# The front of a decoder layer with one product matrix of Wq and Wk and late norms, bv added by VectorE

## What was changed

- The scores no longer come from q and k. The program forms `wqk` = Wk^T (Wq less its row means) once, so that k' = ctx wqk + bias stands in `kT`, and the scores are x k'^T, scaled by the token's 1/std on ScalarE behind the product (`scaled`), plus the part of bq by a second small product (`sb_ps`), added by VectorE (`score`). The router works likewise: its weights are centred, the logits come from the unnormalised `xres`, and the gates take 1/std at the end; `xn` is made late and only for the scatter.
- ctx and Wv come from DRAM in transposed layout, and x in both layouts, so the transposes of xh and ctx and their copies out of PSUM are gone. proj_b is added to both copies of x (`xres` and `xT`).
- v: the matmul that put bv into PSUM (L888) is gone; VectorE adds `bv_t` as it copies v out of PSUM, where ScalarE copied it.
- The pipeline has 4 stages (11 steps), and three of the four turns of group 0's pieces (`STEP_TURNS`) share steps with it. The tables of group 0 are made in the step of quad 4 and no longer in that of quad 5. The order of instructions in a step and of the loads changes.

```diff
-STAGES = 5
-STEP_TURNS = 2
+STAGES = 4
+STEP_TURNS = 3
...
             load_x(0)
-            load_ctx(0)
-
-            sp.wait_ge(bias_in, 32)
-            sp.wait_ge(wsm_in, 64)
+            load_T(0)
             load_x(1)
+            load_T(1)
             load_x(2)
-            load_ctx(1)
-            load_x(3)
-            load_ctx(2)
+            load_T(2)
             sp.wait_ge(fills, 1)
...
             pad(0)
+            load_x(3)
+            load_T(3)
...
# ScalarE
+            def add_proj_bias_T(q):
+                act.wait_ge(xT_in_sem[load_of(X_LOADS, q)], 16)
+                cols = slice(q * TQ * P, (q + 1) * TQ * P)
+                act.activation(xT[:, cols], xT[:, cols], ACT.Identity, bias=projb_c[:, :]).then_inc(x1T_done, 1)
...
-                    act.activation(v[:, :, 0:D], pV[:, :].rearrange("p (t d) -> p t d", t=TQ), ACT.Copy).then_inc(v_done, 1)
...
+                if p is not None:
+                    act.wait_ge(score_ps, p + 1)
+                    act.wait_ge(rstd_done, i + 1)
+                    wait(act, score_done, p)
+                    for j in range(TQ):
+                        t = p * TQ + j
+                        last = act.activation(scaled[:, j, :], sc_ps[:, j, :], ACT.Copy, scale=rstd[:, 0, t:t + 1])
+                    last.then_inc(scaled_done, 1)
...
# VectorE
                 if b is not None:
-                    dve.wait_ge(score_ps, b + 1)
-                    dve.tensor_reduce(smax[:, :], sc_ps, AX.X, ALU.max).then_inc(smax_done, 1)
+                    dve.wait_ge(scaled_done, b + 1)
+                    dve.tensor_tensor(score[:, :, :], scaled[:, :, :], sb_ps, ALU.add).then_inc(score_done, 1)
+                    dve.wait_ge(score_done, b + 1)
+                    dve.tensor_reduce(smax[:, :], score[:, :, :], AX.X, ALU.max).then_inc(smax_done, 1)
...
-                if a is not None:
-                    dve.wait_ge(nmr_done, i + 1)
-                    wait(dve, xhT_ps, a)
-                    for j in range(TQ):
-                        last = dve.tensor_scalar(xh[:, j, :], xres[:, a * TQ + j, :], rstd[:, 0, j:j + 1],
-                                                 nmr[:, 0, j:j + 1], ALU.mult, ALU.add)
-                    last.then_inc(xh_done, 1)
...
+                if p is not None:
+                    if p == 0:
+                        dve.wait_ge(bv_in, 16)
+                    dve.wait_ge(v_ps, p + 1)
+                    wait(dve, pv_ps, p)
+                    dve.tensor_tensor(v[:, :, 0:D], pV[:, :].rearrange("p (t d) -> p t d", t=TQ),
+                                      bv_t[:, :].unsqueeze(1).to_broadcast([P, TQ, D]), ALU.add).then_inc(v_done, 1)
                 piece(chunks_T, 0, r, 1)
                 if d == GQ:
                     chunk_ends(0)
-                if d == GQ + 1:
                     chunk_tables(0)
...
# TensorE
+            pe.matmul(pR[:, 0:D], wk_raw[:, :], wq_c[:, :], start=True, stop=True)
+            pe.matmul(pR[:, D:D + 1], wq_c[:, :], bk_c[:, :], start=True, stop=True)
+            pe.matmul(pR[:, D + 1:D + 1 + S], wk_raw[:, :], bq_c[:, 0:1].to_broadcast([P, S]), start=True, stop=True)
...
+                if c is not None:
+                    pe.wait_ge(x2_done, c + 1)
+                    wait(pe, xnT_done, c)
+                    transposes(pN, xres[:, tiles(c), :]).then_inc(xnT_ps, 1)
+                if p is not None:
+                    pe.wait_ge(ctx_sem[load_of(X_LOADS, p)], 16)
+                    wait(pe, kT_done, p)
+                    pe.matmul(pCK[:, :], wqk, ctxT[:, cols(p)], start=True, stop=True).then_inc(k_ps, 1)
...
+                    for j in range(TQ):
+                        t = p * TQ + j
+                        last = pe.matmul(pV[:, j * D:(j + 1) * D], ctxT[:, t * P:(t + 1) * P], wvT[:, :],
+                                         start=True, stop=True)
+                    last.then_inc(v_ps, 1)
                 piece(turn_chunks, 0, r, 0)
-                if p is not None:
-                    pe.wait_ge(xh_done, p + 1)
-                    wait(pe, qT_done, p)
-                    transposes(pXQ, xh).then_inc(xhT_ps, 1)
-                    pe.wait_ge(ctx_sem[load_of(CTX_LOADS, p)], 16)
-                    wait(pe, kT_done, p)
-                    transposes(pCK, ctx_all[:, tiles(p), :]).then_inc(ctxT_ps, 1)
-                    pe.wait_ge(xhT_done, p + 1)
-                    pe.matmul(pXQ[:, :], w_T[:, 0, :], xhT[:, :], start=True, stop=True).then_inc(q_ps, 1)
...
+                            pe.matmul(sb_ps[h * S:(h + 1) * S, j, :], bq_cols, ctxT[:, col:col + SK], start=True, stop=True)
...
-                    pe.matmul(pV[:, :], ones_f[0:1, :], bv_row[0:1, :].unsqueeze(1).to_broadcast([1, TQ, D]),
-                              start=True, stop=False)
```

More of the change, by code:

```diff
@@ L102, in decoder_layer @@
         eps_c = sb("eps_c", [P, 1])
-        w_raw = sb("w_raw", [P, 3, D])
+        wq_raw = sb("wq_raw", [P, D])
+        wk_raw = sb("wk_raw", [P, D])
+        wvT = sb("wvT", [P, D])
         r_raw = sb("r_raw", [E, D])
-        w_T = sb("w_T", [P, 3, D])
-        r_T = sb("r_T", [P, E])
+        wq_mean = sb("wq_mean", [P, 1])
+        r_mean = sb("r_mean", [E, 1])
+        wq_c = sb("wq_c", [P, D])
+        r_cen = sb("r_cen", [E, D])
+        prep = sb("prep", [P, D + 1 + S + E])
+        wqk = prep[:, 0:D]
+        k_bias = prep[:, D:D + 1]
+        bq_cols = prep[:, D + 1:D + 1 + S]
+        r_T = prep[:, D + 1 + S:D + 1 + S + E]
         W_all = sb("W_all", [P, E * D])
         xres = sb("xres", [P, NT, D])
-        ctx_all = sb("ctx_all", [P, NT, D])
+        xT = sb("xT", [P, T])
+        ctxT = sb("ctxT", [P, T])
         stats = sb("stats", [P, 2, TQ, 6])
@@ L131, in decoder_layer @@
         smax = sb("smax", [P, TQ])
+        scaled = sb("scaled", [P, TQ, SK])
+        score = sb("score", [P, TQ, SK])
         sdiff = sb("sdiff", [P, TQ, SK])
@@ L212, in decoder_layer @@
         x_in = [sem(f"x_in{n}") for n in range(len(X_LOADS))]
-        ctx_sem = [sem(f"ctx_in{n}") for n in range(len(CTX_LOADS))]
-        wsm_in, bias_in, wex_in = sem("wsm_in"), sem("bias_in"), sem("wex_in")
+        ctx_sem = [sem(f"ctx_in{n}") for n in range(len(X_LOADS))]
+        xT_in_sem = [sem(f"xT_in{n}") for n in range(len(X_LOADS))]
+        wqk_in, wv_in, r_in, wex_in = sem("wqk_in"), sem("wv_in"), sem("r_in"), sem("wex_in")
+        bias_in, projbc_in = sem("bias_in"), sem("projbc_in")
         projb_in, bv_in = sem("projb_in"), sem("bv_in")
@@ L439, in put @@
                 act.dma_start(y_v[g][:, ds(m * LC + s % 2 * E, LC), :], yc[s][:, :, :]).then_inc(y_out[s], 16)
-            for i, a, p, b, c, d, r in steps():
+            for i, p, b, c, d, r in steps():
                 lo, hi = norm_blocks(i)
+                now = slice(i * TQ, (i + 1) * TQ)
                 if p is not None:
[L444 to L451, removed]
+                    act.wait_ge(k_ps, p + 1)
+                    wait(act, score_ps, p)
+                    act.activation(kT[:, :], pCK[:, :], ACT.Identity, bias=k_bias).then_inc(kT_done, 1)
                 if b is not None:
@@ L458, in _ @@
                     last.then_inc(prob_done, 1)
-                if p is not None:
-                    act.wait_ge(ctxT_ps, p + 1)
-                    wait(act, v_ps, p)
-                    act.activation(ctxT[:, :], pCK[:, :], ACT.Copy).then_inc(ctxT_done, 1)
+                if lo < hi:
+                    act.wait_ge(mv_done, i + 1)
+                    act.activation(lnv[:, lo:hi, :], mv[:, lo:hi, :, 1], ACT.Ln, bias=eps_c[:, :]).then_inc(lnv_done, 1)
+                    act.wait_ge(lnv_done, i + 1)
+                    act.activation(r0[:, lo:hi, :], lnv[:, lo:hi, :], ACT.Exp, scale=-0.5).then_inc(r0_done, 1)
+                if c is not None:
+                    act.wait_ge(xnT_ps, c + 1)
+                    act.activation(xnT[:, :], pN[:, :], ACT.Copy).then_inc(xnT_done, 1)
+                piece(put, 0, r, 0)
                 if b is not None:
@@ L493, in _ @@
                     act.activation(logit[:, tiles(c), :], lg_ps, ACT.Copy).then_inc(logit_done, 1)
+                piece(put, 0, r, 1)
+                if p is not None:
[6 more added lines that the diff above has]
+                    last.then_inc(scaled_done, 1)
+                if i + 1 < NQ:
+                    add_proj_bias_T(i + 1)
+                piece(put, 0, r, 2)
+                if c is not None:
+                    act.wait_ge(nmr_done, c + 1)
+                    for j in range(TQ):
+                        t = c * TQ + j
+                        last = act.activation(xn[:, t, :], xres[:, t, :], ACT.Identity,
+                                              bias=nmr[:, j:j + 1], scale=rstd[:, 1, i * TQ + j:i * TQ + j + 1])
+                    last.then_inc(xn_done, 1)
                 piece(put, 0, r, 3)
@@ L504, in _ @@
         def _(dve):
-            dve.wait_ge(consts, 1)
+            dve.wait_ge(wqk_in, 32)
```

(129 more changed lines are left out.)

170 lines of the change are left out of this document (75 added, 95 removed).

## The computation

```python
x = x + linear_attention(layernorm(x))     # one block of 64 tokens: leaves proj_b alone
# cross attention over ctx (64 x 64 x 128)
q = layernorm(x) @ Wq.T + bq
k = ctx @ Wk.T + bk
v = ctx @ Wv.T + bv
x = x + softmax(q @ k.T / sqrt(128)) @ v
# mixture of 32 experts, the two best of each token
xn = layernorm(x)
logits = xn @ router_w.T
rw = softmax(logits); vals, idx = top_k(rw, 2)
x = x + sum over the two experts e of a token: vals * (xn @ expert_w[e])
```

## The kernel as it stood

| | |
|---|---|
| time of the profiled execution | 226.38 us |
| its span | 224.6 us |
| busy PE / DVE / ACT / POOL | 138.2 / 131.3 / 80.4 / 126.3 us |
| first and last `ridx` (L722) start at | 44.0 and 114.2 us |
| scatters (L399), x64 | 62.8 us busy, 60.7 us idle before them |
| gathers (L410), x64 | 60.6 us busy, 28.8 us idle before them |
| last gather of the chain starts at | 214.27 us |
| HBM read and written | 19.15 and 18.87 MB |

### Its profile

How to read it: one execution, slowest core, us unless ns; L and a number is a source line. 1 busy time by engine, 2 the same in 40 slices (tenths; PEclk the granted TensorE clock), 3 DMA queues, 4 the chain that set the end, 5 groups by cost and what they waited for, 6 DMA issues and landing times.

```text
span 224.6 us, 3774 instructions
## 1 busy us (share of the span) xinstructions
PE 138.2 (62%) x1008; PEld 106.8 (48%) x1009; DVE 131.3 (58%) x586; ACT 80.4 (36%) x170; POOL 126.3 (56%) x147
## 2 busy tenths in 40 slices
PE   0199989999999997799978944987970000000000
PEld 0156646667675745689877933986860000000000
DVE  0686768899897578866878495242467422222230
ACT  1255486686849294516322421232340000000000
POOL 5000000077777777777777505777777777777740
PEclk9999999999999999557999995699998555555555
DMA  4599999611111113169999786899998343332311
GB/s 129 141 293 292 292 291 298 187 37 61 50 52 55 47 61 93 57 171 266 294 301 332 238 237 189 223 300 335 328 248 239 81 105 79 73 93 58 93 47 47
DMA packets 59076, 38.26 MB, mean 170 GB/s; under 512 B 4497, under 2 KB 55218, under 8 KB 59058
## 3 DMA queue, kind: packets, MB, share of 16 engines
q1 hardware_dynamic: 37152, 20.98, 34.2%
q10 hardware_dynamic: 17810, 8.67, 13.2%
q0 software_dynamic: 4096, 8.40, 12.9%
HBM read 19.15 MB, written 18.87 MB: 169 GB/s over the span
## 4 chain that ended last, share of the span: by engine, by line
PE 42%; POOL 26%; issue 12%; DMA 6%; ACT 5%; DVE 4%; ACTq 1%; SPq 1%; POOLq 1%; DVEq 0%
POOL yg L410 26%; PE pV L811 4%; PE pPT L811 4%; PE pCK L852 4%; PE pXQ L843 4%; PE pXQ L773 3%; PE pV L891 3%; PE pR L915 3%; PE pV L888 3%; PE pO L858 3%; PE pPT L773 2%; PE pCK L773 2%; DMA r_raw<-in_L_ffn_router_w 2%; DMA yrows<-yc 2%; ACT xnT L485 2%
## 5 line engine op out<-in xcount | busy, mean ns | idle before, releaser
L399 POOL DMA_INDIRECT xrows<-xn,ridx x64 | 62.8, 981 | 60.7 <-DVE ridx L722 41.5
L410 POOL DMA_INDIRECT yg<-yrows,yidx x64 | 60.6, 946 | 28.8 <-issue 19.2
L757 DVE SCALAR_TENSOR_TENSOR xres<-yg,gate,xres 128x128 f32<-128x128 f32 x64 | 18.0, 346 | 35.3 <-DMA yg<-yrows,yidx 34.9
L811 PE MATMUL pPT<-W_all,xcT 128*128 x128 | 19.1, 295 | 4.8 <-issue 4.2
L811 PE MATMUL pV<-W_all,xcT 128*128 128x128 f32 (+1 forms) x128 | 19.3, 299 | 3.1 <-DVE xcT L613 3.1
L613 DVE COPY xcT<-pXQ 128x512 f32<-128x512 f32 x16 | 11.1, 692 | 15.5 <-PE pXQ L773 15.4
L811 PEld LDWEIGHTS pPT<-W_all,xcT 128*128 128x128 f32 x128 | 16.5, 202 | 7.3 <-issue 7.3
L811 PEld LDWEIGHTS pV<-W_all,xcT 128*128 128x128 f32 x128 | 17.5, 212 | 4.3 <-issue 2.9
L436 ACT ACTIVATE yc<-pV 128x512 f32<-128x512 f32 x16 | 9.6, 597 | 23.0 <-PE pV L811 22.9
L436 ACT ACTIVATE yc<-pPT 128x512 f32<-128x512 f32 x16 | 9.6, 598 | 20.1 <-PE pPT L811 20.1
L613 DVE COPY xcT<-pCK 128x512 f32<-128x512 f32 x16 | 11.0, 689 | 9.6 <-PE pCK L773 9.3
(11 more groups left out here) (125 smaller groups left out, 264.9 us busy)
## 6 DMA issues: line engine op xcount, KB each, us to landing
yrows<-yc ACTq DMA_DIRECT2D x32, 256.0 KB, 4.3
xrows<-zeros SPq DMA_DIRECT2D x2, 2048.0 KB, 18.7
xc<-xrows SPq DMA_DIRECT2D x16, 256.0 KB, 4.0
xc<-xrows SPq DMA_DIRECT2D x64, 64.0 KB
out<-xres SPq DMA_DIRECT2D x8, 256.0 KB, 2.4
xres<-in_x SPq DMA_DIRECT2D x2, 768.0 KB, 6.3
xrows<-xn,ridx POOLq DMA_INDIRECT x64, 2.2
yg<-yrows,yidx POOLq DMA_INDIRECT x64, 2.6
```

Source lines behind the costliest of these rows:

```text
L399: pool.indirect_dma_start(xrows[q // GQ], bass.IndirectOffsetOnAxis(ap=ridx[:, t, k:k + 1], axis=0), xn[:, t, :], None).then_inc(scat[q // ...
L410: pool.indirect_dma_start(yg[:, t, k, :], None, yrows[g], bass.IndirectOffsetOnAxis(ap=yidx[:, t, k:k + 1], axis=0)).then_inc(yg_in[q][k], 16)
L757: last = dve.scalar_tensor_tensor(xres[:, t, :], yg[:, t, k, :], gate[:, t, k:k + 1], xres[:, t, :], ALU.mult, ALU.add)
L811: last = pe.matmul(pY[s % 2][:, j * D:(j + 1) * D], xcT[s % 2][:, j * P:(j + 1) * P], W_all[:, ds(cols[j], D)], start=True, stop=True)
```

## Expected

The first ridx and group 0's last store, which releases the gathers, were taken to bound the kernel: 226.9 less 14 for earlier gathers, plus 1 for group 1's pieces holding them, gives 214 us, within 206 to 221.

## Timing with the edit

Run time went up by 13.4%.

The change made the kernel slower: 258.45 us (median of 4 runs, 255.42 to 260.26) against 226.97 us before; the ratio is 1.134, 95% interval 1.124 to 1.145. Medians take all runs, ratios and intervals the fast ones alone, and the profiled execution of the kernel after, 260.26 us, is the slowest of its four, so small differences between traces prove little. The profiled execution has a span of 258.5 us against 224.6.

The account below looks back on a forecast made before the run.

Parts of the forecast that it names:

- TensorE loses 3 us: Front step: TensorE loses the bv product, the q product and eight transposes, about 3 us a step.
- VectorE gains nothing net: Front step: VectorE loses xh, about 1.1 us, but gains the v eviction and a score add, about as much.
- the limit becomes VectorE at some 9 us: Front step: with TensorE lighter, VectorE becomes the limit at some 9 us; a quad needed about 10 us before.
- The first ridx, expected at about 35 us: Start of GpSimd's scatters: the first ridx was to come 8 to 10 us sooner, at about 35 us.
- One stage fewer: Front pipeline: one stage less was to bring the first ridx 8 to 10 us sooner.
- GpSimd was to scatter for 82 us with no further wait for a ridx: GpSimd after the first ridx: 64 scatters at 1.28 us each last 82 us, never again waiting for a ridx.
- Group 0's pieces were to take about 38 us: Group 0's pieces: start near 80 us, take about 38 with three front steps among them, against 33 with two.
- The slower case that was named: Front: VectorE's dependent chain stretches a step to 12 us, extra xT delays the ramp; about 230 us. Slower by over 0.5%: 0.06.
- the extra 2 MB of xT delay the start: Start of the kernel, second half of the slower case: 2 MB more of xT to load delays the ramp.
- the 88 forecast: End of the kernel: the 64 gathers and the last adds take 88 us from the first gather, unchanged.

## Review

### Why the prediction was wrong

The forecast was 214 us, faster by 13, within 206 to 221; the kernel took 258.45, slower by 31.5. The main cause is order, not work. The engines are about as busy as before, but the new order makes them wait for one another in a serial chain, and a step of the front takes 13.2 us where it took 9.9. Three places of the order were changed, each alone. With the chain of the front shortened the kernel took 247.4 us, with the small weights loaded first 251.6, and with group 0's pieces begun one step later 252.1. With all three it took 230.5, 27.9 of the 31.5 us. The chain was shortened by moving the attention output (PV, the product of the softmax with v) back ahead of scores and logits, by a second buffer for v, and by moving the places of the last quad (`ridx`) behind the next quad's statistics on VectorE. The kernel before had only the first of these. So the 27.9 us show what the waits cost, and not that its old order alone would bring all of them back.

**Engines' work was added up per step, and the busiest was taken as the step.** This is the step that failed. The forecast said that TensorE loses 3 us, VectorE gains nothing net, and the limit becomes VectorE at some 9 us. The work came out nearly as said. VectorE is busy 131.1 us in all, 131.3 before. In a step at full clock of the kernel with all three changes it is busy 8.7 us, and TensorE 7.2 us against 9.6 before: 2.4 less and not 3; the sum left out the second small product for bq (0.6 us). But a step of the front took 13.2 us (softmax starts from 46.69 to 99.38, four steps) where it had taken 9.9 (38.20 to 68.01, three steps). One quad's softmax, its PV and its attention result x2, and the next quad's softmax input follow one another through ScalarE, TensorE and VectorE, since each engine takes its instructions in the order of the program, as their timelines show. In the kernel before one turn of this loop needed 0.9 us to the start of TensorE's part, 2.7 on TensorE and 5.7 on VectorE, 9.3 us in a step of 9.9. In the kernel after it is 0.9, 3.8 and 6.8 at full clock, 11.5 in all. The change put scores, logits and the bq product (2.1 us) between the softmax and PV, took the k product (1.1 us) out of there, and put the v add (0.69 us) and the score add (0.4 us) into VectorE's part. TensorE had filled 14.3 of 15 us in the kernel before; it had only 10.7 to fill in the same stretch after, and the idle time it gained was of no use to anyone.

**The clock, which the forecast did not price.** The granted clock was 1.00 from 22 to 88 us in the kernel before, where TensorE was busy 62.5 of 66 us. With the waits of the new order it was 0.50 from 60 to 75 us and 0.76 over 22 to 88 us, that is, partly at the lower of its two levels, 1.2 GHz. TensorE's part of the loop then took 5.4 to 6.5 us instead of 3.8 in five of six turns, 11.5 us together. The 6.6 us of it that fall into the four steps above are the whole way from 11.5 to 13.2 us a step. Two products more a step in TensorE's idle time raised the clock over 22 to 100 us from 0.76 to 0.89, and the time fell to 251.6 us, 6.9 less. In its trace 5 us of that stand in TensorE's part of the loop, and 1.8 us came from a start that happened to be sooner. So with less to do and more waits between, TensorE was slower at what remained. The Trainium skill, in "TensorE: Matmul & The Clock Gate", Part 1, states that throttled is the default and that activity releases it. The granted 1.00, 0.50 and 0.89 of these three kernels agree.

**The first ridx, expected at about 35 us, came at 54.2.** One stage fewer was to give 8 to 10 us. The larger loss is a start that the forecast took as unchanged. The diff drops the wait that held the large loads back until the small weights had come. The last of them took 10.66 us to land instead of 4.06 (8.90 to 10.96 in all seven traces without the wait), and the first product after the weights' preparation began at 16.07 us. With a wait put back it began at 8.63 us, the first ridx came at 43.9, and the kernel took 251.6 us. Even so the stage brought nothing to the first ridx, 43.97 us in the kernel before. The first quad's softmax started 4.2 us sooner (16.24 against 20.45), but from there to its ridx it took 27.7 us and not 23.5. The Trainium skill's "DMA: Bandwidth & Descriptors", section "Queues, rings and completion order", states that each DMA engine takes turns between the queues that have work for it, packet by packet. The weights' 10.66 us with the later quads' loads beside them, and 4.06 and 3.27 us with these held back, fit that, though no run here shows the turns themselves.

**GpSimd was to scatter for 82 us with no further wait for a ridx.** Before, it waited once, 41.5 us; after, eight times, 82.5 us. A quad's eight scatters take 10 us, so a step of 13 us starves GpSimd. Each microsecond of a step was therefore on the path.

**Group 0's pieces were to take about 38 us, with no effect on ridx.** They took 53 us from their first transposes (112.9 us) to their last copy out of PSUM (165.8), and the three steps between the ridx of quads 4 and 7 took 42.9 us, 28.9 before. Begun a step earlier, the pieces stand in TensorE's order ahead of the last quad's softmax transposes, and wait for rows that are not there. Even with the front's loop shortened, TensorE stood 5.03 us for the second piece's rows while that softmax was ready, and the ridx of that step came 22.6 us after the one before. One step later alone brought the three steps back to 33.3 us. The forecast had asked when pieces could start and not who stands behind them.

**The slower case that was named** had the right mechanism for the front (a dependent chain on VectorE stretches a step to 12 us), but priced it at 230 us with a small chance. Its other half, that the extra 2 MB of xT delay the start, was not it: with the same bytes and the wait put back, the first ridx came as early as before. The clock and the piece steps were missing from it.

**What held.** The gathers and the rest took 88.9 us from the first gather, as the 88 forecast; the end followed their start. And the bv add on VectorE is not what lost the time. Undone alone in the new order it gave 4.3 us back (254.2), and part of that may be the clock, which was 0.87 over 22 to 100 us with the bv product back on TensorE, and 0.76 without it. Put alone into the kernel before, at the end of VectorE's step, it changed the time by less than 1% (ratio 0.993, 0.988 to 0.998). The rest, 3.6 us between 230.5 and 227, was not taken apart; in that kernel group 0's gathers start at 140.4 us against 136.7 before, which is the same size. Nor were the four stages or the new products of scores and router undone alone.

### What to carry to other kernels

Before adding up engines' work per pipeline step, write down the longest closed loop from one step to the next through all engines' instruction orders, and put each added, moved or removed instruction on it or off it. Here the kernel before had a loop of 9.3 us in a step of 9.9, so a lighter TensorE could gain less than 1 us a step unless the loop became shorter too: its bv product alone taken off (1.05 us a step, with the add on VectorE in its place) moved the time by less than 1%. Reordering one link may only pass the wait to the next: PV ahead of the scores alone took 256.9 us. A wait dropped among the loads, or a later phase begun a step earlier, needs the same question: which instruction of the critical loop now stands behind it?

### What was not expected of the hardware

A lighter TensorE can be a slower one: in the kernel after, with TensorE busy 56.1 of 78 us, the granted clock was 0.76, and the PV products took 378 ns each (22 to 108 us) against 274 ns in the kernel before at 1.00 (22 to 88 us). The busy time does not tell the clock by itself, as it is longer at the lower clock: with two buffers for v, TensorE was busy 54.8 of the same 78 us and the granted clock was 0.84. That second buffer took 0.69 us a step off the loop, 5.5 us in all, and gave 8.6. Its trace has TensorE's part of the loop slowed in one of four turns, where the kernel after has three of four, which would give the rest; that no other cause had a share was not tested.
